# Output projection of an attention block: per-tile products with scaled weights, or per-head transposed blocks with integer weights

### What does this kernel compute?

```python
def _dequant_matmul(x, qw, scales):
    w = (qw.astype(jnp.float32) - ZERO) * jnp.repeat(scales, GS, axis=0)   # GS = 128, ZERO = 8
    return x @ w
...
h = layernorm(x) * (1 + ca) + sa
q, k, v = (_dequant_matmul(h, qw, s) for each)        # 32, 8, 8 heads
scores = einsum(rope(q), rope(k)) / sqrt(HD), causal
attn = softmax(scores)
ctx = einsum(attn, v)
x = x + ga * _dequant_matmul(ctx, qw_o, scales_o)     # (1024, 4096) @ (4096, 512)
h = layernorm(x) * (1 + cb) + sb
x = x + gb * (silu(h @ W_gate.T) * (h @ W_up.T)) @ W_down.T
```

### What does the change do?

The output weights become integers minus 8, which fp32r holds without a low part, and stay without their scales. A unit's (one head's) product is made transposed, in 4 blocks of 128 output columns by 512 tokens, with two matmuls each. The scale is then a column with one value per partition; it is put on when the block leaves PSUM, either by VectorE, which also adds to the sum, or by ScalarE into one of two staging buffers `o_scaled`, from which GpSimd adds. The sums are held transposed in `acc` (grown from 8 to 12 tiles) and turned back at the end by TensorE, 32 transposes in all. A program-wide list says at which tile, into which bank and by which engine each of the 256 blocks goes; blocks lag 12 numbers behind their slots, and the last 13 are made after the loop. In the first half of a group a unit has 2 slots, in the second half 6. The last output bank moves, the weight casts change places, and the products with V are issued in two pieces with a block between them.

```diff
+def block_slots(g, u, t):
+    if g + 1 < NKV and u < HPG:
+        return {2: [("KV", "DVE")], 3: [("CTX", "ACT")]}.get(t, [])
+    if u < HPG:
+        return {2: [("PROJ", "DVE")], 3: [("CTX", "ACT")]}.get(t, [])
+    if g + 1 == NKV and u == UNITS - 1:
+        return {1: [("PROJ", "ACT")], 3: [("CTX", "ACT"), ("PROJ", "DVE")]}.get(t, [])
+    if t == 1:
+        return [("PROJ", "ACT"), ("PROJ", "DVE")] if g + 1 == NKV and u == UNITS - 3 else []
+    return [("CTX" if t == 3 else "PROJ", "ACT"), ("PROJ", "DVE")]
...
-JOBS_AT = {2: (("Q", 0), ("K", 0)), 3: (("Q", 1), ("O", 0)), 4: (("O", 1), ("O", 2)), 5: (("O", 3),),
+JOBS_AT = {2: (("K", 0),), 3: (("O", 0), ("Q", 0)), 4: (("O", 1), ("Q", 1)), 5: (("O", 2), ("O", 3)),
            6: (("Q", 2), ("V", 0)), 7: (("Q", 3),)}
...
-            return {first: [(0, 0, 2 * half - 2)], 2: [(1, 0, 2 * half)]}.get(t, [])
+            return {first: [(0, 0, half - 1), (0, half - 1, 2 * half - 2)], 2: [(1, 0, half), (1, half, 2 * half)]}.get(t, [])
...  GpSimd
-            def wo_lo_part(job):
-                pool.wait_ge(w_hi_done, FULL_RANK[job] + 1)
-                pool.tensor_tensor(wo_lo[h][:, :], w_full[:, :], f32(wo_hi[h][:, :]),
-                                   ALU.subtract).then_inc(w_lo_done, 1)
+            def block_add(k):
+                rank = BLOCK_RANK[k]
+                pool.wait_ge(block_copied, rank + 1)
+                wait_block_summed(pool, block_before(k))
+                pool.tensor_tensor(out_sums(k), out_sums(k), o_scaled[:, rank % 2, :], ALU.add).then_inc(block_added, 1)
...  ScalarE
-            def wo_hi_part(job):
-                act.copy(wo_hi[h][:, :], w_full[:, :]).then_inc(w_hi_done, 1)
+            def block_copy(k, bank):
+                rank = BLOCK_RANK[k]
+                act.wait_ge(block_ready, k + 1)
+                if rank >= 2:
+                    act.wait_ge(block_added, rank - 1)
+                act.activation(o_scaled[:, rank % 2, :], bank, ACT.Copy, scale=out_scale(k)).then_inc(block_copied, 1)
...  VectorE
-                dve.scalar_tensor_tensor(out=w_full[:, :], in0=w_int[:, slot, :], scalar=-ZERO,
-                                         in1=w_scale[:, :], op0=ALU.add, op1=ALU.mult).then_inc(w_dequant, 1)
+            def block_sum(k, bank):
+                dve.wait_ge(block_ready, k + 1)
+                wait_block_summed(dve, block_before(k))
+                dve.scalar_tensor_tensor(out=out_sums(k), in0=bank, scalar=out_scale(k), in1=out_sums(k),
+                                         op0=ALU.mult, op1=ALU.add).then_inc(block_summed, 1)
-            def out_add(number, tile, src):
-                dve.wait_ge(out_ready, number + 1)
-                dve.tensor_tensor(acc[:, tile, :], src, acc[:, tile, :], ALU.add).then_inc(out_added, 1)
+            def out_scale_part(i):
+                dve.wait_ge(out_turned, i + 1)
+                dve.wait_ge(mod2_steps, 8)
+                dve.tensor_tensor(acc[:, i, :], PROJ, gate_a, ALU.mult).then_inc(out_scaled, 1)
...  TensorE
-            def project_out(i, out):
-                q = slice(i % TPB * P, (i % TPB + 1) * P)
-                for h in range(HPG):
-                    pe.matmul(out, ctx_hi[:, h, q], wo_hi[h][:, :], start=(h == 0), stop=False)
-                    pe.matmul(out, ctx_hi[:, h, q], wo_lo[h][:, :], start=False, stop=False)
-                    mm = pe.matmul(out, ctx_lo[:, h, q], wo_hi[h][:, :], start=False, stop=(h == HPG - 1))
-                mm.then_inc(out_ready, 1)
+            def out_block(k, bank):
+                unit, block = k // KT, k % KT
+                h, c = unit % HPG, slice(block * P, (block + 1) * P)
+                if block == 0:
+                    pe.wait_ge(ctx_lo_done, unit + 1)
+                    wait_weight(pe, (unit // UNITS, "O", h))
+                pe.matmul(bank, wo[h][:, c], ctx_hi[:, h, :], start=True, stop=False)
+                pe.matmul(bank, wo[h][:, c], ctx_lo[:, h, :], start=False, stop=True).then_inc(block_ready, 1)
+            def turn_out(i, bank):
+                half, at = i // TPB, i % TPB
+                if at == 0:
+                    for block in range(KT):
+                        wait_block_summed(pe, (NU - (1 if half else HPG + 1)) * KT + block)
+                for block in range(KT):
+                    mm = pe.transpose(bank[:, block * P:(block + 1) * P],
+                                      acc[:, TPB + half * KT + block, at * P:(at + 1) * P], ident[:, :])
+                mm.then_inc(out_turned, 1)
...  the loop of TensorE over the tiles
-                for side, j0, j1 in pv_parts(n):
+                parts = pv_parts(n)
+                for k, (side, j0, j1) in enumerate(parts):
+                    if k and len(blocks) > 1:
+                        out_block_at(n, blocks[0][0], blocks[0][1])
...
                     times_v(unit - 1, side, j0, j1)
...
-                    project_out(outs[n], out_bank(n))
+                for k, bank, _ in blocks[1 if parts and len(blocks) > 1 else 0:]:
+                    out_block_at(n, k, bank)
...  TensorE after the loop
-            for i in range(TPB):
-                project_out(TPB + i, LAST_OUT[i])
+            for k in range(NBLOCKS - KT, NBLOCKS):
+                tail_block(k)
+            for i in range(TPB):
+                turn_out(TPB + i, LAST_OUT[i])
```

More of the change, by code:

```diff
@@ new lines, with all_blocks @@
+BLOCKS_LATE = HPG * 3
+NBLOCKS = NU * KT
+def all_blocks():
+    blocks, at = [], {}
+    for n in range(NT):
+        slots = block_slots(n // TILES, n // TPB % UNITS, n % TPB)
+        for bank, engine in slots:
+            number = all_blocks_upto(n) + slots.index((bank, engine)) - BLOCKS_LATE
+            if number >= 0:
+                at.setdefault(n, []).append((number, bank, engine))
+                blocks.append((number, engine))
+    first = len(blocks)
+    blocks += [(number, "DVE" if number % 2 else "ACT") for number in range(first, NBLOCKS)]
+    return blocks, at, first
@@ new lines, in all_blocks_upto, with block_before, early_query @@
+def all_blocks_upto(n):
+    return sum(len(block_slots(k // TILES, k // TPB % UNITS, k % TPB)) for k in range(n))
+BLOCKS, BLOCKS_AT, TAIL_BLOCK = all_blocks()
+BLOCK_ENGINE = [engine for _, engine in BLOCKS]
+BLOCK_RANK = [BLOCK_ENGINE[:k].count(BLOCK_ENGINE[k]) for k in range(NBLOCKS)]
+assert [number for number, _ in BLOCKS] == list(range(NBLOCKS))
+def block_before(k):
+    unit = k // KT
+    return k - (1 if unit % HPG else HPG + 1) * KT
+def early_query(n):
+    return any(bank == "PROJ" for _, bank, _ in BLOCKS_AT.get(n, ()))
@@ new lines, in proj_uses @@
+def proj_uses():
+    uses = []
+    for n in range(NT):
+        query = [("Q", n // TPB + AHEAD_Q, n % TPB)] if n // TPB + AHEAD_Q < NU else []
+        blocks = [("O", k, 0) for k, bank, _ in BLOCKS_AT.get(n, ()) if bank == "PROJ"]
+        tokens = [("A", 2 * (n % TPB // 2) + i, 0) for i in range(2)] if n // TPB == NU - 1 and n % TPB in (0, 2) else []
+        uses += query + blocks + tokens
+    return uses + [("O", k, 0) for k in range(TAIL_BLOCK, NBLOCKS) if TAIL_BANK[k - TAIL_BLOCK] == 7]
@@ L115, in all_turns @@
+TAIL_BANK = (7, 3, 7, 3, 7, 4, 5, 7, 4, 5, 7, 4, 6)
+PROJ_USES = proj_uses()
 def all_turns():
@@ L160, in load_tiles @@
     for number in range(10, len(JOBS_LIST)):
-        back = 1 if JOBS_LIST[number][1] == "O" and JOBS_LIST[number - 1][1] == "O" else 2
-        at.setdefault(JOB_TILE[JOBS_LIST[number - back]] + 1, []).append(number)
+        at.setdefault(JOB_TILE[JOBS_LIST[number - 2]] + 1, []).append(number)
     return at
@@ L175 @@
 LOAD_AT = load_tiles()
[L176 to L181, removed]
+CAST_RANK = {_job: _rank for _rank, _job in enumerate(JOBS_LIST)}
 JOB_ROW = {"K": JWK, "V": JWV, "Q": JWQ, "O": JWO}
@@ L201, in attention_phase @@
         wq, q_places = [x[0] for x in q_parts], [x[1] for x in q_parts]
[L202 to L205, removed]
+        wo = [sbuf(f"wo{h}", [P, H], F32R) for h in range(HPG)]
+        w_int, o_scaled = sbuf("w_int", [P, 2, H], I32), sbuf("o_scaled", [P, 2, QB])
         s_cols = sbuf("s_cols", [P, KT, NKV * JOBS])
@@ L330, in wait_turn_bank, with out_sums, out_scale, wait_block_read @@
                 eng.wait_ge(turn_lo, CHUNKS_UPTO[number] + chunk + 1)
-        def out_bank(n):
-            return KV_BANK[1] if n % TILES < TILES // 2 and n // TILES + 1 < NKV else PROJ
+        def out_sums(k):
+            unit = k // KT
+            return acc[:, TPB + unit % UNITS // HPG * KT + k % KT, :]
+        def out_scale(k):
+            unit, block = k // KT, k % KT
+            row = unit // UNITS * JOBS + JWO + unit % HPG
+            return s_cols[:, block, row:row + 1]
+        def wait_block_read(eng, k):
+            if BLOCK_ENGINE[k] == "DVE":
+                eng.wait_ge(block_summed, BLOCK_RANK[k] + 1)
+            else:
+                eng.wait_ge(block_copied, BLOCK_RANK[k] + 1)
+        def wait_block_summed(eng, k):
+            if k < 0:
```

(166 more changed lines are left out.)

110 lines of the change are left out of this document (37 added, 73 removed).

### What does the profiler show before the change?

The page is one execution under the profiler, slowest core; times in us unless marked ns, Lnnn a source line. Parts: engine busy times, 40 slices in busy tenths (PEclk is TensorE's granted clock), DMA queues, the critical chain, the costliest instruction groups (busy, mean ns, idle before and its releaser), DMA issues. The chain is left out here.

```text
span 1275.2 us, 19623 instructions
## 1 busy us (share of the span) xinstructions
PE 1168.0 (92%) x6848; PEld 982.3 (77%) x6848; DVE 885.7 (69%) x1516; ACT 618.7 (49%) x1344; POOL 618.2 (48%) x474
## 2 busy tenths in 40 slices
PE   3679999999999999999999999999998698899997
PEld 2467888888888888888888888888886587678786
DVE  6869658866886688667866786678677775654534
ACT  2246555655565556455645564557454364224221
POOL 2568437744774476447644764466354345401100
PEclk9789999999999999999999999999999899899999
DMA  5224212321232123212311231124133220222222
GB/s 207 66 65 120 66 43 58 108 59 43 59 108 59 42 59 108 58 43 69 106 52 42 75 103 47 42 67 109 42 92 107 56 87 9 71 75 75 62 75 91
DMA packets 50877, 93.20 MB, mean 73 GB/s; under 512 B 7820, under 2 KB 8076, under 8 KB 50780
## 3 DMA queue, kind: packets, MB, share of 16 engines
q1 hardware_dynamic: 50780, 91.94, 25.0%
HBM read 68.72 MB, written 2.23 MB: 56 GB/s over the span
## 5 line engine op out<-in xcount | busy, mean ns | idle before, releaser
L700 ACT CAST pT_hi<-ps 128x512 fp32r<-128x512 f32 (+3 forms) x384 | 172.0, 483 | 245.8 <-PE ps L1182 245.0
L705 ACT ACTIVATE probs<-ps,neg_max 128x256 f32<-128x256 f32 (+7 forms) x256 | 191.6, 748 | 84.9 <-DVE neg_max L860 83.9
L860 DVE TENSOR_REDUCE neg_max<-ps 128x1 f32<-128x256 f32 (+7 forms) x256 | 190.5, 745 | 54.1 <-PE ps L1173 53.6
L855 DVE TENSOR_TENSOR pT_lo<-ps,pT_hi 128x512 fp32r<-128x512 f32 (+3 forms) x384 | 200.3, 549 | 35.3 <-ACT pT_hi L700 34.1
L1219 PE MATMUL ps<-pT_hi,v_hi 128*128 128x256 f32 x640 | 191.3, 299 | 4.5 <-DVE pT_lo L855 4.5
L1221 PE MATMUL ps<-pT_hi,v_lo 128*128 128x256 f32 x640 | 180.8, 282 | 0.0
L1220 PE MATMUL ps<-pT_lo,v_hi 128*128 128x256 f32 x640 | 180.3, 282 | 0.0
L1182 PE MATMUL ps<-ident,probs 128*128 128x128 f32 x1152 | 170.1, 275 | 10.3 <-DVE pT_lo L855 7.9
L819 DVE SCALAR_TENSOR_TENSOR q_raw<-ps,s_cols,q_raw 128x512 f32<-128x512 f32 x192 | 142.6, 743 | 51.9 <-PE ps L1149 51.1
L580 POOL TENSOR_TENSOR ctx_lo<-ctx_full,ctx_hi 128x512 fp32r<-128x512 f32 x63 | 87.2, 1384 | 177.1 <-ACT ctx_hi L724 177.0
L1182 PEld LDWEIGHTS ps<-ident,probs 128*128 128x128 f32 x1152 | 126.0, 141 | 17.0 <-issue 8.9
(11 more groups left out here) (190 smaller groups left out, 2540.6 us busy)
## 6 DMA issues: line engine op xcount, KB each, us to landing
w_int<-in_wjobs SPq DMA_DIRECT2D x80, 256.0 KB, 3.6
gates<-q_raw SPq DMA_DIRECT2D x128, 128.0 KB, 2.3
z<-r_scratch SPq DMA_DIRECT2D x63, 256.0 KB, 3.6
raw<-in_ffn SPq DMA_DIRECT2D x28, 384.0 KB, 3.1
w_scale<-in_sjobs SPq DMA_DIRECT2D x32, 256.0 KB, 3.3
k_sined<-k_raw SPq DMA_DIRECT2D x32, 128.0 KB, 2.3
pT_hi_place<-in_x SPq DMA_DIRECT2D x3, 1024.0 KB, 10.0
out<-acc SPq DMA_DIRECT2D x8, 256.0 KB, 3.0
```

What stands on the lines that cost most here:

```text
L700: act.copy(turned_parts(n, j0, nj)[0], chunk_view(n, c, nj)).then_inc(turn_hi, 1)
L705: act.activation(probs_view(n), scores_view(n), ACT.Exp, bias=neg_max[:, n % 2:n % 2 + 1], scale=-1.0, accum_out=row_sum[:, unit % 2, t:t ...
L855: dve.tensor_tensor(lo, chunk_view(n, c, nj), f32(hi), ALU.subtract).then_inc(turn_lo, 1)
L860: dve.tensor_reduce(neg_max[:, n % 2:n % 2 + 1], view, AX.XY if len(view.shape) == 3 else AX.X, ALU.min).then_inc(min_ready, 1)
```

### How long did it take before?

| | before |
|---|---|
| median of 3 runs | 1277.07 us (1276.41 to 1277.89) |
| profiled execution, its own time | 1276.94 us |
| profiled execution, its span | 1275.2 us |
| PE (TensorE matmul) busy | 1168.0 us, 92% of the span |
| DVE (VectorE) busy | 885.7 us, 69% |
| ACT (ScalarE) busy | 618.7 us, 49% |
| POOL (GpSimd) busy | 618.2 us, 48% |
| granted TensorE clock, mean | 0.981 |

### What happened to the run time?

The kernel now needs 4.8% more time.

The changed kernel takes 1338.49 us (median of four, 1337.90 to 1340.37), against 1277.48 us (median of four) for the kernel before on the same chip: 4.8% slower, ratio 1.048 with a 95% interval from 1.0462 to 1.0499.

The account below looks back on a forecast made before the run. TensorE was taken to bound the attention loop. From 1277 us, 58 for removed matmuls and 10 for the old wait came off, 5 for transposes and 20 for new waits went on: 1234 us, range 1208 to 1260.

Parts of the forecast that it names:

- 256 matmuls fall away, about 58 us: TensorE's output matmuls in the attention loop: 768 become 512, as integer weights need no low part; about 58 us saved.
- They fall mostly in the first half of a group, the second half keeps 48: Output matmuls per group: first half goes from 48 to 16 as eight blocks; second half keeps 48 as 24 blocks.
- I count on half of the old wait at the bank, 10 us: TensorE's 19.1 us wait at output tiles for VectorE's eviction of the shared bank: half expected to go, 10 us.
- 20 us on new waits: Cost added for reading each block before its bank is used again and for the longer closing chain: 20 us.
- VectorE fills near 90% of a shortened first half: VectorE's load in a group's first half: near 90% of a shortened stretch, so not all the gain survives.
- The closing steps get a longer chain: End of the kernel: longer chain, within 20 us for new waits; 32 transposes back on TensorE add about 5 us.
- Strongest way to the other side: the staging buffers fill, ScalarE halts, about 1342 us: GpSimd lacks spare time; ScalarE and softmax halt, 16 us in each of eight second halves, about 1342 us; slower given 0.08.

### Why was the prediction wrong?

The main cause: in the wide half of every group (its units 4 to 7, which see up to 1024 keys; units 0 to 3 are the narrow half) ScalarE read a query part out of the one PSUM bank that the output blocks share too late for the block behind it, because the split of an earlier tile's turned chunks and an exponential stood ahead of that read in ScalarE's order. With that read alone moved ahead the kernel took 1287.81 us in place of 1338.49: 50.7 of the 61.0 us by which the change is slower than before. The 53.8 us that then remain above the forecast of 1234 us are in part VectorE's load in the narrow half and GpSimd's adds (13.6 and 23.5 us when each was relieved alone, below), and in part open.

- "256 matmuls fall away, about 58 us": right. With just these taken out of the kernel before, the time fell by 57.1 us.
- "They fall mostly in the first half of a group, the second half keeps 48": right, and it is part of why the outcome was so bad. In group 3, one of the six inner groups, the wide half had nothing to gain and got six evictions a unit; it went from 70.9 to 79.3 us. The narrow half had about 7 us to gain and went from 55.6 to 56.2.
- "I count on half of the old wait at the bank, 10 us": right in size for the old wait, and blind to the new one. The output matmuls' wait for VectorE's read of a query part fell from 22.6 to 0.5 us; the query matmuls' wait for the same reads grew from 9.6 to 20.3 us, so some 11 us were saved. But the bank is now filled up to three times within one tile, and in 28 of the units TensorE waited 39.7 us for ScalarE's read of the first query part. To count the wait before was not enough; who reads the bank after, and what stands ahead of that read in the reader's order, had to be walked through.
- "20 us on new waits": the step of the sum that failed. The six inner groups became 8.1 us longer each instead of 7.3 us shorter (32 matmuls at 0.23 us), so the waits, with what they brought along, came to about 15 us a group, over 90 us in six groups alone. In group 3 TensorE's listed waits grew by 8.0 us, from 4.8 to 12.8, and the clock took an estimated 3.4 us: behind two gaps of some 2 us in which TensorE did next to nothing it was granted 0.50 to 0.93 for a few us, 1.00 before; three of the six groups lost half as much to it. The rest of the 15 us stands in no listed wait and was not traced to a cause.
- "VectorE fills near 90% of a shortened first half": right in kind, though the half was not shortened. VectorE was busy 46.1 of 56.2 us (82%), and TensorE waited for its block reads. With ScalarE's query part already read sooner (1287.81 us), to have VectorE read one block ahead of four other operations changed nothing (1286.94 us), and to give that block to ScalarE brought 13.6 us (1274.26 us): it was the load and not the order.
- "The closing steps get a longer chain", with 5 us for the transposes: too small. The last group and the closing steps took 13.5 us more, 5.2 us of them in the group's tiles and 8.3 us behind its last mask matmul. There the last transposes wait 4.7 us for GpSimd's last add, which is new; a block's 4.1 us for VectorE's last split is not, for a wait of 4.5 us for the same split stood there before. The granted clock of the whole stretch was 0.90, and 0.96 before. These steps were not tested by themselves.
- "Strongest way to the other side: the staging buffers fill, ScalarE halts, about 1342 us": near in its number by luck, and wrong in its mechanism. No eviction of ScalarE's is listed as waiting for GpSimd, and all that ScalarE waits for GpSimd is 6.8 us, in front of other operations. With the adds cut to one column the time fell by 27.5 us, and by 23.5 us where the query part was already read sooner. What the traces show of GpSimd's cost is that it slows VectorE, whose busy time fell from 931.6 to 913.8 us without the adds; that this is the whole cost was not shown. Among VectorE's multiplications of two SBUF operands, that of the queries took 867 ns before, 1036 ns after and 939 ns with the adds cut to one column, and that of the keys 713, 1121 and 712 ns, while a sum with one operand in PSUM stayed at 743, 740 and 741 ns. The Trainium skill, "GPSIMD Engine Reference", section 1 (Specifications), has GpSimd share its SBUF interfaces with VectorE and contend with VectorE's instructions that have two SBUF inputs; these means agree with it.

The Trainium skill, "PSUM — Partial Sum Buffer", section "Engine vs sequencer instructions", says that "ScalarE/VectorE/GpSimdE queues are strict FIFO". The trace agrees: a finished query part waited in its bank through the last 0.53 us of a 0.91 us idle time of ScalarE's, since a split that was not ready yet came first in its order.

What stays open: with the query part read sooner the kernel issues as many output matmuls as the kernel before with its low part left out, and takes 67 us more (1287.8 and 1220.6 us). Of these, groups 1 to 6 make 49 us (127.6 and 119.4 us a group) and the last group with the closing steps 19 us (174.3 and 155.5). VectorE's load, 13.6 us by the block given to ScalarE, and the adds, 23.5 us, are parts of it that overlap by an amount that no run here measured: either one alone brings the narrow half from some 55.5 to some 53.2 us, where the kernel with the low part left out takes 52.0. Neither shortens the wide half, which stays at some 71.5 us where the clock did not fall, for 67.4; the waits that are left there, for the query sums and for ScalarE's evictions, were not separated, and nor were the closing steps.

### What carries over to other kernels?

When a bank is to be used more often, list its uses in TensorE's order and, for each, the engine that empties it and what stands ahead of that read in the engine's own order; a share of busy time does not show it (ScalarE was at 51%). Price removed matmuls by the distance of their starts, and then ask half by half whether the removed work lies where an eviction was already late. A first repair to try is to move the read that frees the bank ahead of the long operation, into the engine's idle time; here that alone brought 50.7 us.

### What did the runs show of the hardware that was not expected?

TensorE's granted clock fell behind single gaps of about 2 us in a stretch that was otherwise full: 2.25 us with 0.01 us of matmul were followed by 0.66 and 0.58, and 2.25 us with 0.41 us by 0.93, 0.50 and 0.81; 0.50 is the lower of its two levels, 1.2 GHz, 1.00 the upper, 2.4 GHz. This was in group 3 of the changed kernel. Shorter waits in the same group, of 1.2 us once in each of three units, left it at 1.00.

Not every such gap did this. In the kernel with the query part read sooner, the first scores of group 3's wide half wait as long (2.6 us) for the same read, VectorE's of a block, and the clock stayed at 1.00 (us, TensorE busy first, the clock third from the end):

```profile
486.15:488.40 2.25, 0.00 (x0) 0.00 (x0) 2.25 (x4) 1.25 (x3) 2.14 (x2) 1.00 0.44 117
488.40:490.65 2.25, 1.96 (x12) 1.76 (x13) 0.59 (x2) 0.17 (x1) 2.12 (x2) 1.00 0.00 0
490.65:492.90 2.25, 2.25 (x13) 1.82 (x13) 2.07 (x6) 2.25 (x5) 1.07 (x2) 1.00 0.46 117
```

In groups 1, 2 and 5 of that kernel it fell behind this gap, and those groups took about 128.5 us where groups 3 and 4 took 127.0: one such fall cost about 1.5 us. What decides whether a gap of this length lowers the clock is not shown by these runs.
